# A second DMA queue for half of each adjacency pair, and earlier item groups, in a graph layer on eight cores

### What is the reference?

```python
def _layernorm(x, axis=-1, eps=1e-05):
    m = jnp.mean(x, axis=axis, keepdims=True)
    v = jnp.var(x, axis=axis, keepdims=True)
    return (x - m) / jnp.sqrt(v + eps)

def reference(x, adj, item_feat, W_item, b_item, W_user, b_user):
    user = jnp.maximum(_layernorm(x, axis=-1), 0.0)
    h = item_feat @ W_item.T + b_item          # 10000 x 128
    b = user @ W_user.T + b_user               # 10000 x 128
    return x + jax.nn.relu(adj @ h + b)        # adj is 10000 x 10000
```

### What does the change do?

Each load of a pair of tiles is divided at column 1280 of 2500: SyncE issues the first part, ScalarE the second, from its own place in its order of work, and both count on the same semaphore. The tables place the later item groups earlier (the last at tile 49, it was 60). The last six tiles are cut otherwise, the plain float32 products are gone, the products with the low parts of bank 2's three end pieces stand behind the high ones, and VectorE finishes the banks at other places.

```diff
--- before.py
+++ after.py
@@ -29,8 +29,9 @@
 BANKS = len(WIDTHS)
 BANK_AT = [sum(WIDTHS[:b]) for b in range(BANKS)]
 END_TILES = 6
-
-END_CUTS = ((2, 2, 2), (2, 2, 1, 1), (3, 3))
+GROUP_TILES = 6
+
+END_CUTS = ((2, 2, 2), (2, 2, 2), (3, 2, 1))
 UNIT = -(-USERS // 16) * 16
 
 Piece = namedtuple("Piece", "tiles banks")
@@ -48,9 +49,8 @@
 N_PIECES = len(PIECES)
 
 
-PLAIN = LAST_PIECE[BANKS - 1]
-LAST_SPLIT = tuple(LAST_PIECE[:BANKS - 1]) + (PLAIN - 1,)
-FINISH_AFTER = LAST_PIECE[1]
+LOW_BEHIND = LAST_PIECE[1] + 1
+FINISH_AFTER = (LAST_PIECE[0] + 1, LAST_PIECE[2], LAST_PIECE[2])
 
 
 SINGLES = 6
@@ -65,19 +65,19 @@
 A_UNITS, HIGH_UNITS, LOW_UNITS = 12, 8, 6
 
 
-GROUP_SIZES = (END_TILES,) * (TILES // END_TILES)
+GROUP_SIZES = (GROUP_TILES,) * (TILES // GROUP_TILES)
 GROUPS = len(GROUP_SIZES)
 GROUP_TILE = [sum(GROUP_SIZES[:g]) for g in range(GROUPS)]
 GROUP_OF = [g for g, size in enumerate(GROUP_SIZES) for _ in range(size)]
-GROUP_COLS = END_TILES * HID
+GROUP_COLS = GROUP_TILES * HID
 ITEM_SLOTS, SUM_SLOTS, H_SLOTS = 4, 2, 3
 
 
 
-LOAD_BEFORE = [None, 0, 5, 7, 10, 13, 21, 27, 30, 35, 46, 50, 58]
-H_BEFORE = [0, 3, 8, 12, 16, 20, 25, 30, 36, 42, 48, 54, 60]
-BIAS_AFTER = [None, 4, 9, 13, 17, 21, 26, 31, 37, 43, 49, 56, 61]
-H_AFTER = [None, 5, 12, 14, 21, 25, 31, 37, 43, 49, 55, 61, 67]
+LOAD_BEFORE = [None, 0, 3, 7, 10, 13, 19, 25, 30, 32, 33, 42, 47]
+H_BEFORE = [0, 3, 8, 9, 15, 20, 24, 28, 32, 37, 41, 45, 49]
+BIAS_AFTER = [None, 4, 9, 13, 17, 24, 25, 31, 34, 38, 44, 50, 56]
+H_AFTER = [None, 5, 12, 14, 19, 27, 31, 37, 43, 49, 55, 61, 67]
 
 XG = -(-USERS // P)
 XPAD = XG * P
@@ -112,7 +112,7 @@
 ACT = mybir.ActivationFunctionType
 
 assert USERS * CORES == N_USER and sum(WIDTHS) == USERS and TAIL_ROWS <= TAIL_COLS
-assert sum(GROUP_SIZES) == TILES and GROUP_TILE[-1] == TILES - END_TILES
+assert sum(GROUP_SIZES) == TILES
 assert all(piece_cols_ <= UNIT for piece_cols_ in (n * w for cuts, w in zip(END_CUTS, WIDTHS) for n in cuts))
 
 assert all(sum(cuts) == END_TILES for cuts in END_CUTS)
@@ -166,7 +166,22 @@
     return LOADS[before[-1]][-1] + 1 if before else 0
 
 
-assert all(raw_freed(load) <= PLAIN for load in range(N_LOADS))
+SPLIT_AT = 1280
+
+
+def shared(load):
+
+    return len(LOADS[load]) == 2
+
+
+def shared_after(load):
+
+    return max(raw_freed(load) + 1, LOADS[load][0] // 2 - 3)
+
+
+def landed(load):
+
+    return 16 * sum(2 if shared(k) else 1 for k in range(load % A_UNITS, load + 1, A_UNITS))
 
 
 def raw_at(i):
@@ -255,7 +270,6 @@
         high_done = sem("high_done")
         low_done = sem("low_done")
         piece_used = sem("piece_used")
-        plain_used = sem("plain_used")
         bank_finished = sem("bank_finished")
 
         eps_set = sem("eps_set")
@@ -311,6 +325,9 @@
             first_, last_ = HALVES[half]
             return slice(first_ * P, last_ * P)
 
+        def block_of(load):
+            return adj_blocks[BLOCK_AT[load]:BLOCK_AT[load + 1]].rearrange("(p c) -> p c", p=P)
+
         @block.sync
         def _(sp):
             def load_items(g):
@@ -323,9 +340,10 @@
                 pieces, cols = LOADS[load], load_cols(load)
                 if raw_freed(load):
                     sp.wait_ge(low_done, raw_freed(load))
-                source = adj_blocks[BLOCK_AT[load]:BLOCK_AT[load + 1]].rearrange("(p c) -> p c", p=P)[:, 0:cols]
                 at = raw_at(pieces[0])
-                sp.dma_start(a_ring[:, at:at + cols], source).then_inc(a_in[load % A_UNITS], 16)
+                cols = SPLIT_AT if shared(load) else cols
+                sp.dma_start(a_ring[:, at:at + cols],
+                             block_of(load)[:, 0:cols]).then_inc(a_in[load % A_UNITS], 16)
 
             sp.dma_start(first[:, :], first_cols).then_inc(first_in, 16)
             for load, pieces in enumerate(LOADS):
@@ -354,8 +372,16 @@
                 nc.scalar.activation(group(h_high, H_SLOTS, g), group(h_sum, SUM_SLOTS, g),
                                      ACT.Copy).then_inc(h_high_done, 1)
 
+            def load_second_part(load):
+
+                if raw_freed(load):
+                    act.wait_ge(low_done, raw_freed(load))
+                at, cols = raw_at(LOADS[load][0]), load_cols(load)
+                act.dma_start(a_ring[:, at + SPLIT_AT:at + cols],
+                              block_of(load)[:, SPLIT_AT:cols]).then_inc(a_in[load % A_UNITS], 16)
+
             def high_piece(i):
-                act.wait_ge(a_in[LOAD_OF[i] % A_UNITS], (LOAD_OF[i] // A_UNITS + 1) * 16)
+                act.wait_ge(a_in[LOAD_OF[i] % A_UNITS], landed(LOAD_OF[i]))
                 if pieces_before(i, HIGH_UNITS):
                     act.wait_ge(piece_used, pieces_before(i, HIGH_UNITS))
                 nc.scalar.activation(ring(high_ring, HIGH_UNITS, i), raw(i),
@@ -365,8 +391,11 @@
             act.wait_ge(eps_set, 1)
             nc.scalar.activation(std[:, 0:1], eps[:, :], ACT.Sqrt)
             high_h(0)
-            for i in range(PLAIN):
+            for i in range(N_PIECES):
                 high_piece(i)
+                for load in range(N_LOADS):
+                    if shared(load) and shared_after(load) == i:
+                        load_second_part(load)
                 if i == X_COPY:
                     act.wait_ge(x_t_done, 1)
                     for half in range(2):
@@ -427,9 +456,7 @@
 
             def finish_bank(b):
 
-                dve.wait_ge(piece_used, LAST_SPLIT[b] + 1)
-                if b == BANKS - 1:
-                    dve.wait_ge(plain_used, N_PIECES - PLAIN)
+                dve.wait_ge(piece_used, LAST_PIECE[b] + 1)
                 dve.wait_ge(x_t_copied, 2)
                 cols = slice(BANK_AT[b], BANK_AT[b] + WIDTHS[b])
                 nc.vector.scalar_tensor_tensor(out=xo[:, cols], in0=sums[b][:, 0:WIDTHS[b]], scalar=0.0,
@@ -493,10 +520,9 @@
                 for g in range(1, GROUPS):
                     if H_AFTER[g] == i:
                         low_h(g)
-                if i == FINISH_AFTER:
-                    finish_bank(0)
-            for b in range(1, BANKS):
-                finish_bank(b)
+                for b in range(BANKS):
+                    if FINISH_AFTER[b] == i:
+                        finish_bank(b)
 
         @block.tensor
         def _(pe):
@@ -544,21 +570,8 @@
                 pe.wait_ge(low_done, i + 1)
                 for tile in piece.tiles:
                     for b in piece.banks:
-                        last = product(i, tile, h_high, a_low, b, stop=i in LAST_SPLIT and tile == piece.tiles[-1])
+                        last = product(i, tile, h_high, a_low, b, stop=i in LAST_PIECE and tile == piece.tiles[-1])
                 last.then_inc(piece_used, 1)
-
-            def multiply_plain(i):
-
-                piece = PIECES[i]
-                pe.wait_ge(h_summed, GROUPS)
-                pe.wait_ge(a_in[LOAD_OF[i] % A_UNITS], (LOAD_OF[i] // A_UNITS + 1) * 16)
-                b = piece.banks[0]
-                for tile in piece.tiles:
-                    at = (GROUPS - 1) % SUM_SLOTS * GROUP_COLS + (tile - GROUP_TILE[-1]) * HID
-                    lo, hi = product_cols(piece, tile, b)
-                    last = nc.tensor.matmul(sums[b][:, 0:WIDTHS[b]], h_sum[:, at:at + HID], raw(i)[:, lo:hi],
-                                            start=False, stop=False)
-                last.then_inc(plain_used, 1)
 
             def transpose_users(spare):
                 for half in range(2):
@@ -613,9 +626,10 @@
                         nc.tensor.matmul(sums[b][:, 0:WIDTHS[b]], w_user[:, :],
                                          user_t[:, BANK_AT[b]:BANK_AT[b] + WIDTHS[b]], start=False, stop=False)
                 multiply_high(i)
-                if i == PLAIN - 1:
-                    for p in range(PLAIN, N_PIECES):
-                        multiply_plain(p)
+                if i >= LOW_BEHIND:
+                    continue
+                multiply_low(i)
+            for i in range(LOW_BEHIND, N_PIECES):
                 multiply_low(i)
 
 
```

### What does the profiler show before the change?

One profiled execution on the slowest core, in us unless ns is written; L12 is line 12 of the kernel. 1 busy time (PEld: TensorE's weight loads), 2 busy tenths in 40 slices (PEclk: granted clock), 3 DMA queues, 4 the chain that ended last, 5 costly groups with the idle time before them and its releaser, 6 DMA issues.

```text
span 181.4 us, 2411 instructions; the slowest of 8 cores (179.1 to 181.4 us)
## 1 busy us (share of the span) xinstructions
PE 168.2 (93%) x895; PEld 140.6 (78%) x895; DVE 143.6 (79%) x149; ACT 110.3 (61%) x104; POOL 0.7 (0%) x6
## 2 busy tenths in 40 slices
PE   6829969997999999999999999999999999999991
PEld 4618858785888888888878888788688887888781
DVE  3169798867999699679669899588697879969780
ACT  3062838759585665758278574665874497666830
POOL 1000000000000000000000000000000000000000
PEclk9996999999999999999999999999999999999998
DMA  4999999999999999999999999999999998999932
GB/s 142 250 310 310 323 350 334 342 339 344 346 284 360 337 335 353 327 358 318 340 342 350 326 340 354 334 341 348 326 332 308 317 344 282 285 320 325 322 116 100
DMA packets 10459, 56.74 MB, mean 313 GB/s; under 512 B 1184, under 2 KB 1472, under 8 KB 6992
## 3 DMA queue, kind: packets, MB, share of 16 engines
q1 hardware_dynamic: 10448, 56.59, 94.5%
HBM read 55.95 MB, written 0.64 MB: 312 GB/s over the span
## 4 chain that ended last, share of the span: by engine, by line
DMA 49%; PE 25%; DVE 9%; issue 6%; SPq 6%; ACT 4%; DVEq 0%; ACTq 0%
DMA a_ring<-adj_blocks 49%; PE sums L522 23%; DVE low_ring L424 6%; SPq L328 3%; ACT high_ring L361 2%; SPq L319 2%; PE h_ps L515 1%; ACT stacked_tail L385 1%; DVE h_sum L409 1%; DVE h_low L416 1%; PE sums L559 1%; SPq L335 0%; SPq L333 0%; SPq L334 0%; DVE xo L435 0%
## 5 line engine op out<-in xcount | busy, mean ns | idle before, releaser
L424 DVE TENSOR_TENSOR low_ring<-a_ring,high_ring 128x1250 fp32r<-128x1250 f32 (+2 forms) x80 | 110.3, 1416 | 22.7 <-ACT high_ring L361 22.3
L361 ACT ACTIVATE high_ring<-a_ring 128x1250 fp32r<-128x1250 f32 (+2 forms) x80 | 94.1, 1212 | 50.9 <-DMA a_ring<-adj_blocks 50.7
L522 PE MATMUL sums<-high_ring,h_high 128*128 128x512 f32 (+1 forms) x231 | 59.8, 365 | 4.8 <-ACT high_ring L361 4.7
L522 PE MATMUL sums<-low_ring,h_high 128*128 128x512 f32 (+1 forms) x231 | 59.2, 362 | 2.3 <-DVE low_ring L424 2.2
L522 PE MATMUL sums<-high_ring,h_low 128*128 128x512 f32 (+1 forms) x231 | 58.2, 358 | 0.0
L522 PEld LDWEIGHTS sums<-high_ring,h_high 128*128 128x128 f32 x231 | 38.3, 191 | 12.7 <-issue 6.5
L522 PEld LDWEIGHTS sums<-low_ring,h_high 128*128 128x128 f32 x231 | 38.1, 191 | 11.6 <-DVE low_ring L424 4.8
L522 PEld LDWEIGHTS sums<-high_ring,h_low 128*128 128x128 f32 x231 | 38.1, 191 | 7.0
L354 ACT ACTIVATE h_high<-h_sum 128x768 fp32r<-128x768 f32 x13 | 10.8, 832 | 12.5 <-DVE h_sum L409 12.5
L515 PE MATMUL h_ps<-first,item_ring 128*128 128x128 f32 x144 | 18.1, 275 | 0.0
L515 PEld LDWEIGHTS h_ps<-first,item_ring 128*128 128x128 f32 x144 | 17.0, 191 | 0.5
(11 more groups left out here) (38 smaller groups left out, 25.3 us busy)
## 6 DMA issues: line engine op xcount, KB each, us to landing
a_ring<-adj_blocks SPq DMA_DIRECT2D x27, 1250.0 KB, 20.2
a_ring<-adj_blocks SPq DMA_DIRECT2D x18, 625.0 KB, 10.0
item_ring<-item_groups SPq DMA_DIRECT2D x12, 384.0 KB, 19.4
a_ring<-adj_blocks SPq DMA_DIRECT2D x5, 512.0 KB, 7.9
a_ring<-adj_blocks SPq DMA_DIRECT2D x2, 339.0 KB, 5.4
xr<-x_rows SPq DMA_DIRECT2D x1, 640.0 KB, 11.6
a_ring<-adj_blocks SPq DMA_DIRECT2D x2, 256.0 KB, 6.3
out<-xo SPq DMA_DIRECT2D x2, 256.0 KB, 2.1
```

Source lines behind the costliest of these rows:

```text
L361: nc.scalar.activation(ring(high_ring, HIGH_UNITS, i), raw(i), ACT.Copy).then_inc(high_done, 1)
L424: nc.vector.tensor_tensor(ring(low_ring, LOW_UNITS, i), raw(i), ring(high_ring, HIGH_UNITS, i).bitcast(F32), ALU.subtract).then_inc(low_do ...
L522: return nc.tensor.matmul(sums[b][:, 0:WIDTHS[b]], weights[:, at:at + HID], moving[:, lo:hi], start=start, stop=stop)
```

### How fast was the old version?

| what | value |
|---|---|
| median of 3 runs | 182.43 us |
| the profiled execution | 183.24 us |
| its span on the slowest core (core 5) | 181.4 us |
| spans of the 8 cores | 179.1 to 181.4 us |
| PE busy | 168.2 us, 93% |
| DVE busy | 143.6 us, 79% |
| ACT busy | 110.3 us, 61% |
| packets of the queue that SyncE fills | 56.59 MB, 94.5% of 16 engines' span |

### What happened to the run time?

New time over old: 1.0434, so slower.

The changed kernel takes 190.69 us (median of 10 runs, 189.05 to 192.32), the kernel before 182.55 us on the same chip: ratio 1.0434, 95% interval 1.0402 to 1.0466. The ratio compares the fast runs alone, seven of the changed kernel's ten, so it is a little under the quotient of the two medians. The kernel is slower by 4.3%, outside the range of the prediction.

A forecast was written before the change was run, and what follows sets the result against it. The prediction took transfers to set the pace first and TensorE's work after that. Sum: 182.4 - 0.1 (new end) - 0.35 (item groups) + 0.2 (who goes first), about 182.1 us, range 180.4 to 184.2 us.

The forecast's parts named there:

- A second queue can't lift a DMA share of 1.01 much: Across the DMA engines, already at a share of 0.96 to 1.01 from 60 us: the second queue was given no gain.
- Who goes first: 0.2 us against the sum: At the start, second halves issued by ScalarE share the engines with the first tiles still landing: 0.2 us added.
- The slower side, 184.1 us: At the start, one second half of 1.9 us ahead of what TensorE waits for leaves a lasting gap: 184.1 us.
- The bytes "are unchanged": Whole kernel: bytes unchanged and work nearly so; no cost was given for dividing the pairs.
- Earlier item groups gain 0.2 to 0.5 us: One or two item groups move from the later TensorE-ruled stretch to the transfer-ruled one: a gain of 0.2 to 0.5 us.
- the new end 0.1 us: Last piece: plain products of 1.16 us give way to nine split products of about 1.0 us, a gain of 0.1 us.
- the stretch in which transfers rule: Early part of the kernel, where transfers set the pace, ended by a 19.52 us adjacency wait beginning at 53.10 us.
- the prediction's trade: Each earlier item group adds about 1.1 us of transfers where they rule and removes 1.34 us of products where TensorE rules.

### Why was the prediction wrong?

**The outcome and its main cause.** The forecast was 182.1 us, a small gain; the kernel takes 190.69 us, 4.3% more. The main cause is the order in which the bytes arrive. With two queues the DMA engines took turns between them (361 data packets of SyncE's queue and 353 of ScalarE's from 60 to 70 us), and the short queue, ScalarE's, got through its halves of pairs a median of 9.6 us before SyncE's queue brought the other halves (6.2 to 9.6 us on the eight cores). About three such halves of 610 KB, 1.87 MB or 5.7 us of transfers, lay useless in the ring while the tile that was needed next was waited for; tile 5 landed at 28.97 us with two queues and at 22.07 us with one. Two comparisons show it: the kernel before with its pairs divided and the second halves in ScalarE's queue, its tables and its end left alone, took 190.67 us (1.0415 of the kernel before on its chip), and the changed kernel with all transfers back in SyncE's queue took 184.45 us (1.0069).

**"A second queue can't lift a DMA share of 1.01 much."** Right. From 20 to 120 us the rates of the eight cores were 328 to 331 GB/s with two queues and 330 to 332 with one. The Trainium skill, DMA: Bandwidth & Descriptors, section Issuing engines are not separate DMA queues, says that transfers issued by different engines run on the same 16 DMA engines and interleave; the nearly equal rates agree.

**"Who goes first: 0.2 us against the sum."** This is the step that failed, and by its size: the mechanism was named. The difference between the two ratios, 1.0434 and 1.0069, is 3.65%, some 6.7 us of 183. The prediction took the 2.7 us of idle time from 20 to 60 us as a measure of what could be added. Idle time there bounds what can be won; it says nothing of what can be lost. That followed the bytes that went ahead of the tile that was needed: on the slowest core two to four half pairs at a time had landed without their other halves, from tiles 8 and 9 to tiles 40 and 41.

**The slower side, 184.1 us.** It had the right mechanism with one transfer of some 1.9 us in front, at the start alone. Measured, three were in front at once, and later tiles were overtaken as well: with the first three pairs issued whole by SyncE the time was still 190.4 us, as the next halves overtook in their place. With each of ScalarE's halves issued four pieces later it was 186.3 us, and with ScalarE's parts cut to 130 KB, as many as before, 185.63 us. Both leave ScalarE the same number of issues, so its instruction stream isn't what cost the time. Nor is a gap at the start never made up, as the prediction had it: with the halves issued later TensorE reached tile 9 6.9 us behind the changed kernel with all transfers in SyncE's queue, and tile 60 2.3 us behind it. By the same measure the changed kernel had caught up from 7.7 us behind at tile 9 to 5.6 us by tile 30, and then a wait of 3.68 us at 94 us, with half clock behind it, put it 9.5 us behind at tile 32. To this wait the new tables added: SyncE had stood for a free item slot and issued its half 10.2 us after ScalarE's.

**What wasn't counted: the clock.** TensorE's granted clock was 0.83 from 20 to 40 us and 0.93 and 0.90 from 80 to 120 us, all 1.00 in the kernel before (0.93, 1.00 and 1.00 with all transfers in one queue). In each case TensorE had stood waiting for a tile first (2.22 and 2.09 us among others before 36 us, 3.68 us at 94 us), and part of the stretch then ran at 1.2 GHz in place of 2.4. Of the 7.7 us by which the slowest core's span grew, 4.7 are more idle time and 3.0 more busy time with nearly the same work. The Trainium skill, TensorE: Matmul & The Clock Gate, Part 1: The HAM clock gate, says that the clock is gated by how busy TensorE has been recently; the falls behind the waits agree.

**The bytes "are unchanged": the division of the pairs was put at nothing.** The bytes are unchanged, but the rate isn't. With each pair divided into two transfers the eight cores loaded at 330 to 332 GB/s from 20 to 120 us in one queue, for 337 to 340 before, and at 327 to 331 in the kernel before with divided pairs and two queues, so neither the tables nor the end is the reason. Over the first 126.73 us, in which the kernel before has transfers on its chain of waits, 2% would be some 2.5 us. This is an estimate; no run divides the pairs and changes nothing else.

**"Earlier item groups gain 0.2 to 0.5 us, the new end 0.1 us."** Not borne out in the total: all that isn't the queue came to a loss of 0.7% (184.45 us in one queue; interval 0.43% to 0.94%), about 1.3 us. The estimate above would cover this loss and leave room for a small gain, but how much belongs to the division, the tables and the end stays open, as no run tells them apart. The prediction also read the chain of waits too short. It took the transfer that ended at 72.6 us for the end of the stretch in which transfers rule; in the kernel before the last one on the chain ends at 126.73 us, and with all transfers in one queue, divided and with the new tables, at 161.20 us. Work taken out of the stretch behind it was thus worth less than the prediction's trade says. Putting item groups 9 and 10 ahead of tiles 34 and 38 in the two-queue kernel gave 190.15 us: the wait at 94 us vanished and idle time came at 100 to 140 us.

### What carries over to other kernels?

When the DMA engines are already busy all the time, a second queue brings no bytes sooner in sum; it gives up the order of one queue. Before transfers are spread, ask what each queue holds, how far each can run ahead, and whether the parts of one buffer would land together: here halves of 610 KB that landed up to 15.3 us ahead of the others, about three at a time, cost 3.65% of the kernel, and parts of 130 KB with the same lead much less (185.63 us for 190.69). If a stream must have its own queue, holding it back by its place in the issuing order or keeping it small in bytes limits the loss. The one balance that was tried by hand was rough: the leads still swung from -7.2 to 6.1 us. And dividing a transfer has a price of its own: here the rate was some 2% lower in every kernel with divided pairs.

### What did the runs show that wasn't expected?

Issuing transfers later made the kernel faster, from 190.69 to 186.3 us. The turns went by packets and not by bytes: with ScalarE's packets at 1040 bytes for 4880, its queue still finished 342 of them from 60 to 70 us beside 417 of SyncE's (353 beside 361 before), and moved 0.36 MB for 1.72. And where two queues count on one semaphore, the medians of the profile's page from issue to landing came out the wrong way round, 10.5 us for SyncE's parts and 17.9 us for ScalarE's, where the packets of each queue say 17.8 and 9.2 us.
